# Grouped attention items in a four-layer kernel: the first item's maxima in two slots, the squares on ScalarE, jobs placed at other steps

**Profiler page.** The page is one execution under the profiler, slowest core; times in us unless marked ns, Lnnn a source line. Parts: engine busy times, 40 slices in busy tenths (PEclk is TensorE's granted clock), DMA queues, the critical chain, the costliest instruction groups (busy, mean ns, idle before and its releaser), DMA issues. The chain is left out here.

```text
span 3822.0 us, 69724 instructions
## 1 busy us (share of the span) xinstructions
PE 3542.6 (93%) x27496; PEld 1555.8 (41%) x27496; DVE 2455.8 (64%) x4495; ACT 1698.3 (44%) x2142; POOL 1988.7 (52%) x964
## 2 busy tenths in 40 slices
PE   4989999999987888888999999999999999999997
PEld 1444444444432222223444444444444444444443
DVE  5666666666666787775666666666666666666664
ACT  3434444444444565664444444444444444444443
POOL 3655555555551000025555555555676566656655
PEclk7999999999999999999999999999999999999998
DMA  3000000000000000000000000000000000000000
GB/s 132 10 9 8 3 9 10 8 3 8 8 4 8 1 8 9 1 9 9 1 10 9 9 1 10 10 9 1 10 9 10 1 10 9 9 1 10 3 1 23
DMA packets 47503, 39.44 MB, mean 10 GB/s; under 512 B 2768, under 2 KB 40784, under 8 KB 47184
## 3 DMA queue, kind: packets, MB, share of 16 engines
q1 hardware_dynamic: 47184, 34.99, 2.9%
HBM read 32.88 MB, written 2.10 MB: 9 GB/s over the span
## 5 line engine op out<-in xcount | busy, mean ns | idle before, releaser
L473 POOL TENSOR_TENSOR acc<-acc,pt 128x1024 f32<-128x1024 f32 x576 | 1379.2, 2394 | 262.6 <-ACT pt L945 220.6
L945 ACT ACTIVATE pt<-ps_st 128x1024 f32<-128x1024 f32 x768 | 744.3, 1021 | 649.7 <-PE ps_st L667 649.7
L487 POOL TENSOR_TENSOR o_un<-o_un,rinv 128x512 f32<-128x512 f32 x112 | 141.6, 1264 | 1220.7 <-DVE rinv L1223 1220.7
L1190 DVE CUSTOM_DVE_ANT_0 ps_sm<-ps_sm,bias_m 128x512 f32<-128x512 f32 x760 | 510.8, 713 | 386.6 <-PE ps_sm L632 386.4
L709 PE MATMUL ps_j<-pt,v 128*64 128x512 f32 x3072 | 707.3, 603 | 3.3 <-ACT pt L945 2.0
L1190 DVE CUSTOM_DVE_ANT_0 ps_sm<-ps_sm,bias_m,nmx 128x512 f32<-128x512 f32 x760 | 543.5, 756 | 70.0 <-PE ps_sm L632 60.6
L561 PE MATMUL ps_j<-w_h,ctx_h 128*128 128x128 f16 x3072 | 529.9, 220 | 1.8 <-DVE k_l L1107 0.9
L561 PE MATMUL ps_j<-w_l,ctx_h 128*128 128x128 f16 x3072 | 527.8, 220 | 0.0
L561 PE MATMUL ps_j<-w_h,ctx_l 128*128 128x128 f16 x3072 | 527.8, 220 | 0.0
L1223 DVE RECIPROCAL rinv<-rinv 128x256 f32<-128x256 f32 x224 | 391.3, 1748 | 69.0 <-ACT rinv L950 69.0
L561 PE MATMUL ps_j<-ctx_h,w_h 128*128 128x512 f16 x896 | 342.6, 382 | 30.5 <-DVE w_l L1107 21.4
(11 more groups left out here) (132 smaller groups left out, 4914.8 us busy)
## 6 DMA issues: line engine op xcount, KB each, us to landing
pt<-ctx_t SPq DMA_DIRECT2D x8, 1024.0 KB, 5.4
w_raw<-wk SPq DMA_DIRECT2D x28, 256.0 KB, 2.8
w_raw<-wv SPq DMA_DIRECT2D x24, 256.0 KB, 3.5
wo_raw<-wo SPq DMA_DIRECT2D x28, 128.0 KB, 2.0
w_raw<-wq SPq DMA_DIRECT2D x24, 128.0 KB, 2.9
x<-x_t SPq DMA_DIRECT2D x4, 512.0 KB, 10.9
out_t<-x SPq DMA_DIRECT2D x4, 512.0 KB, 2.8
w_raw<-wq SPq DMA_DIRECT2D x4, 256.0 KB, 3.2
```

The source lines that it names most:

```text
L473: G.tensor_tensor(total, first, pt[:, n % RING, :], ALU.add).then_inc(s_acc, 1)
L487: G.tensor_tensor(o, o, rinv[:], ALU.mult).then_inc(s_o, 1)
L945: A(pt[:, n % RING, :], src.rearrange("p h q -> p (h q)"), ACT.Exp).then_inc(s_exp, 1)
L1190: last = V.tensor_tensor_reduce(out=src[:, h, :], in0=src[:, h, :], in1=bias_m[:, t, half * HALF:(half + 1) * HALF], scale=-1.0, scalar=nm ...
```

**Old kernel.**

| | before |
|---|---|
| time, median of 3 runs | 3823.87 us (3823.28 to 3823.95) |
| the profiled execution's own time | 3823.77 us |
| its span | 3822.0 us |
| mean granted clock of TensorE | 0.984 |
| PE busy | 3542.6 us (93%) |
| PE weight loads busy | 1555.8 us (41%) |
| DVE busy | 2455.8 us (64%) |
| POOL busy | 1988.7 us (52%) |
| ACT busy | 1698.3 us (44%) |

**Reference program.**

```python
def wide(x, ctx, mask_A, mask_B, Wq, Wk, Wv, Wo, bo, tok_A, tok_B):
    q, k, v = heads(x @ Wq), heads(ctx @ Wk), heads(ctx @ Wv)
    logits = einsum('bhqd,bhkd->bhqk', q, k) * 64 ** -0.5
    col_bias[:, tok_A], col_bias[:, tok_B] = -20 * (1 - mask_A), -20 * (1 - mask_B)
    probs = softmax(logits + col_bias)
    return merge(einsum('bhqk,bhkd->bhqd', probs, v)) @ Wo + bo + x
def grouped(x, ctx, wq, wk, wv, wo, norm_w):
    xn = x * rsqrt(mean(x * x, -1) + 1e-5) * norm_w
    q, k, v = groups(xn @ wq), kv_heads(ctx @ wk), kv_heads(ctx @ wv)
    attn = softmax(einsum('bgrtd,bsgd->bgrts', q, k) * 0.25)
    return x + merge(einsum('bgrts,bsgd->btgrd', attn, v)) @ wo
```

**Patch.** Five things are done. The first grouped item's maxima 0 to 7 stay in slot 31 (in ps_sm), and 8 to 15 move to the start of slot 32 (in ps_st). The squares for the RMS norm move from VectorE to ScalarE. In the grouped slots jobs are put at other steps: the second output projection goes into the next slot, the second half of the keys ahead of the first attention, reciprocals and low parts to other places in VectorE's order; the queries of items 32 and 33 go to the end of slots 30 and 31. The last grouped slot has 20 steps and does its last four score units itself, which before were at the head of slot 48. The rows of the token columns are made by one VectorE instruction in each of five slots (8 to 12 and 52 to 56) in place of five in a row (slots 4 and 40).

```diff
         def maxima_in(p, u):
-            return ps_st[:, u % 2] if G0 < p <= G1 else ps_sm[:]
+            late = G0 < p <= G1 or p == G0 and u >= KT
+            return ps_st[:, u % 2] if late else ps_sm[:]
...
-                if rms_batch(s) is not None:
+                if rms_batch(s) is not None and grouped(s):
                     split_x(GROUPED, rms_batch(s))
                 if past:
                     normalize(s - 1)
...
                 if past:
                     output_lo(s - 1)
                 if summing:
-                    for kt in range(3, KT):
+                    add(s, 3)
+                if rms_batch(s) is not None and not grouped(s):
+                    split_x(GROUPED, rms_batch(s))
+                if summing:
+                    for kt in range(4, KT):
                         add(s, kt)
...
-                if p == G0 + 1 and u < 2:
+                if p == G0 and KT <= u < KT + 2:
                     pe.wait_ge(s_exp, units(G0))
                 elif p == G1 + 1 and u == 0:
                     pe.wait_ge(s_exp, units(G1))
-                elif G0 < p <= G1:
+                elif G0 < p <= G1 or p == G0 and u >= KT:
...
+            def first_group_slot():
+
+                s = G0
+                maxima(s, 8)
+                maxima(s, 9)
+                mean_squares(rms_batch(s))
+                maxima(s, 10)
+                attend(s - 1, 1)
+                maxima(s, 11)
+                project_k(s + 2, 0, 0)
+                maxima(s, 12)
+                sums(s - 1)
+                maxima(s, 13)
+                project_k(s + 2, 0, 1)
+                maxima(s, 14)
+                maxima(s, 15)
+
             def group_slot(s):
-                for i in range(16):
-                    if grouped(s + 1):
+                first, last = s == G0, s == G1 - 1
+                if first:
+                    first_group_slot()
+                for i in range(20 if last else 16):
+                    if not last:
                         maxima(s + 1, i)
-                    elif i % 2 == 0:
+                    elif i < 16 and i % 2 == 0:
                         maxima(s + 1, i // 2)
                     if i >= 4:
                         group_scores(s, i - 4)
-                    elif grouped(s - 1):
+                    elif not first:
                         group_scores(s - 1, 12 + i)
-                    if i == 0:
-                        if rms_batch(s) is not None:
-                            mean_squares(rms_batch(s))
-                        if not grouped(s - 1):
-                            attend(s - 1, 1)
-                    if i < 8 and i % 2 == 0 and grouped(s - 1):
+                    if i == 0 and s == G0 + 1:
+                        mean_squares(rms_batch(s))
+                    if i < 8 and i % 2 == 0 and not first:
                         group_attend(s - 1, 4 + i // 2)
-                    if i in (1, 3):
-                        rows_of_maxima(s, i // 2)
+                    if i == 0 and s > G0 + 1:
+                        project_out(s - 2, 1)
+                    if i in (2, 3):
+                        rows_of_maxima(s, i - 2)
                     if i in (5, 6):
-                        project_k(s + 2, 0, i - 5)
-                    if i == 7:
+                        if first:
+                            project_out(s - 1, i - 5)
+                        else:
+                            project_k(s + 2, 0, i - 5)
+                    if i == 7 and not first:
                         sums(s - 1)
+                    if i in (8, 9):
+                        project_k(s + 2, 1, i - 8)
                     if i >= 8 and i % 2 == 0:
                         group_attend(s, i // 2 - 4)
-                    if i in (8, 9):
-                        project_k(s + 2, 1, i - 8)
                     if i == 10:
-                        if has_values(s + 1):
+                        if has_values(s + 1) and not last:
                             project_v(s + 1, 0)
                         if early_bias(s) is not None:
                             bias_matrix(early_bias(s))
                     if i == 11:
                         project_q(s + 2, 0)
-                    if i == 12 and has_values(s + 1):
+                    if i == 12 and has_values(s + 1) and not last:
                         project_v(s + 1, 1)
                     if i == 13 and grouped(s + 2):
                         project_q(s + 2, 1)
-                    if i >= 14:
-                        project_out(s - 1, i - 14)
-                if not grouped(s + 1):
+                    if i == 15 and not first:
+                        project_out(s - 1, 0)
+                    if last and i == 16:
+                        project_out(s - 1, 1)
+                    if last and i == 17:
+                        project_v(s + 1, 0)
+                if last:
+                    group_attend(s, 6)
+                    project_v(s + 1, 1)
                     rows_of_maxima(s + 1, 0)
+                    group_attend(s, 7)
 
             for s in range(-2, N + 1):
                 if grouped(s):
...
                 reaches(act, s_out, 2 * p)
                 A(o_h[:], o_un[:, p % 2, :], ACT.Copy).then_inc(s_o_h, 1)
 
+            def squares(b):
+                act.wait_ge(s_x, 2 * (G0 - B + b) + 2)
+                reaches(act, s_xs, B * GROUPED + b)
+                A(sq[:], of_batch(x32, b), ACT.Square).then_inc(s_sq, 1)
+
...
             def group_slot(s):
-                for i in range(16):
-                    if i == 7 and grouped(s - 1):
+                first, last = s == G0, s == G1 - 1
+                if first:
+                    root_mean_squares(rms_batch(s))
+                    sums_out(s - 1)
+                    keys_hi(s + 2, 0)
+                for i in range(20 if last else 16):
+                    if i == 7 and not first:
                         group_out(s - 1)
-                    if i == 8:
+                    if i == 8 and not first:
                         sums_out(s - 1)
                     if i == 10:
                         keys_hi(s + 2, 1)
                         queries_hi(s + 2, 1)
                     if i >= 4:
                         exponentials(s, i - 4)
-                    elif grouped(s - 1):
+                    elif not first:
                         exponentials(s - 1, 12 + i)
                     if i == 0:
                         columns_of_maxima(s)
-                    if i == 1 and rms_batch(s) is not None:
+                    if i == 1 and s == G0 + 1:
                         root_mean_squares(rms_batch(s))
-                    if i == 7:
+                    if i == (3 if first else 12):
+                        output_hi(s - 1)
+                    if i == 7 and not first:
                         keys_hi(s + 2, 0)
+                    if i == 9 and first:
+                        squares(rms_batch(s + 1))
                     if i == 10:
-                        if has_values(s + 1):
+                        if has_values(s + 1) and not last:
                             values(s + 1, 0)
                         if early_bias(s) is not None:
                             bias_out(early_bias(s))
-                    if i == 11:
-                        output_hi(s - 1)
-                    if i == 12 and has_values(s + 1):
+                    if i == 13 and has_values(s + 1) and not last:
                         values(s + 1, 1)
+                    if i == 18 and last:
+                        values(s + 1, 0)
                 if s % B == 0:
                     weights_hi(set_of(s) + 1)
                     wo_hi(set_of(s))
-                if not grouped(s + 1):
+                if last:
                     columns_of_maxima(s + 1)
+                    values(s + 1, 1)
...
-            def token_rows(w):
+            def token_rows(w, step):
 
                 buf = 1 if w == 1 else 0
                 if w == 1:
                     dve.wait_ge(s_init, 1)
                 elif w == 2:
                     dve.wait_ge(s_st, units(G0))
+                    dve.wait_ge(s_bias, 8)
                     dve.wait_ge(s_xs, 2 * B)
-                    dve.wait_ge(s_bias, 8)
+                if step:
+                    dve.wait_ge(s_tok, 4 * w + step)
 
                 def equal(i):
                     return tok_f[:, w, i:i + 1]
 
-                V.tensor_scalar(own_t, iota[:], equal(0), None, ALU.is_equal)
-                link(V.tensor_scalar(other_t, iota[:], equal(2), None, ALU.is_equal))
-                V.scalar_tensor_tensor(own_t, iota[:], equal(1), own_t, ALU.is_equal, ALU.max)
-                link(V.scalar_tensor_tensor(other_t, iota[:], equal(3), other_t, ALU.is_equal, ALU.max))
-                V.scalar_tensor_tensor(ext_k[:, buf, :], own_t, flag(FLAG_M), other_t, ALU.add, ALU.is_gt
-                                       ).then_inc(s_ext_k, 1)
-                dve.wait_ge(s_ext_k, w + 1)
```

(199 more changed lines are left out.)

5 lines of the change are left out of this document (2 added, 3 removed).

**After the run.** The edit saved 1.9% of the run time.

| | before | after |
|---|---|---|
| median | 3823.70 us (4 runs) | 3753.11 us (4 runs, 3752.37 to 3754.75) |
| ratio | | 0.9814, 95% interval 0.9802 to 0.9826 |
| the profiled execution: time, span | 3823.77, 3822.0 us | 3752.62, 3750.8 us |
| mean granted clock | 0.984 | 0.985 |

The kernel is 1.9% faster, 70.6 us, where 44 us were forecast and 67 us was the edge of the range. The mean clock is 0.984 and 0.985. The busy times of the page of after are those of before within 15 us on every engine; TensorE's fell by 11.4 us for the same 27496 matmuls, so the rest, some 60 us, is waiting that went away.

What follows compares the result with a forecast made beforehand. Small waits in TensorE's in-order queue in the grouped slots and at their edge were taken to bound the kernel; 6 + 20 + 18 + 4 = 48 us off 3823.9 gave near 3776, with new waits 3780 us, range 3757 to 3805.

Steps and rivals of the forecast that it cites:

- in the wide slots TensorE has no gap worth taking: Wide slots: TensorE was taken to have no waiting worth removing there, so no gain was credited.
- the diff acts only there: Claim that the change acts only in the grouped slots and the two at their edge, where neither TensorE nor VectorE is full.
- the forecast's own sum of 48: Total credited saving: 6 + 20 + 18 + 4 = 48 us off 3823.9 us.
- Token rows in five steps: Token rows spread over wide slots fit VectorE's slack, removing a 4.9 us TensorE wait and low clock: about 6 us saved.
- The edge: Before the grouped slots, 1100 to 1220 us: split maxima and squares on ScalarE save 14 us idle, 6 us clock.
- Steady grouped slots: New job order cuts waits for q_l, key halves and rinv, 2.5 us a slot; credited 1.3 us in 14 slots: 18.
- the discount for VectorE's queue: Steady grouped slots: VectorE's queue was expected to give back part of the removed waits, leaving 1.3 us credited per slot.
- The last grouped slot: End of the grouped stretch: this slot runs its final four steps itself, credited with 4 us.
- The way to the other side: Moved maxima lengthen the first grouped slot; delayed exponentials add about 1 us per grouped slot: about 3835 us; slower, chance 0.04.

**Why the prediction was wrong.**

The direction was right (3753.11 us against 3823.70), the size was not: 3780 us with a range from 3757 to 3805 was forecast.

The main cause of the measured outcome is the place of the weights' low parts in VectorE's wide slots. The diff moves the low parts of the next weight set from ahead of the first output addition to behind it. The kernel before with that single move took 3785.35 us against 3826.16 us of before on the same chip, 41 us less of the whole 71; the kernel after with it undone took 3791.92 us, 39 us more. In VectorE's wide slot `add_out(s - 1, 0)` now stands ahead of `weights_lo(set_of(s) + 1)`; the list of five things and the extract of the diff ahead of the prediction leave this move out. Before, TensorE's second output projection waited 1.5 us in every fourth wide slot for the PSUM bank that this addition frees, and 42.6 us over the whole span for additions to `x`.

The step that failed was the first one: that "in the wide slots TensorE has no gap worth taking" and "the diff acts only there", in the grouped stretch. TensorE's busy share is 9 tenths nearly throughout the wide slots. A wait of 1.5 us in one slot of four, of some 32 us each, is 1.2% of the time there and leaves the digit at 9, and there are twenty-one such slots, besides slot 28 with 4.5 us. The lines that move the low parts stand in the wide slots and were put at nothing, and the waits that the prediction prices lie between 1380 and 1530 us; over the whole span TensorE waited 42.6 us, in 39 waits, for `x`. With some 35 us added for that move (what its undoing adds between the traces), the forecast's own sum of 48 would have been 83: too much, because the edge was credited with too much.

Point by point:

- Token rows in five steps: 6 us forecast. With them back in one run the kernel took 3764.17 us, 11 us more, of which the traces show 7.6 in the slots concerned. The one run that was priced, in slot 40 (a wait of 4.9 us), was right by itself: its slot is 5.6 us longer. The other, in slot 4, a wide slot, had a wait of 8.9 us, costs 10.0 us and was left out. The steps were taken as free and cost 0.3 to 1.2 us in each slot that carries one, 4.0 us for five, so that the part priced at 6 us is worth 1.6.
- The edge: 20 us forecast, 5 us found between items 28 and 34, and 4.5 of them are the weights' low parts in slot 28. Slots 30 to 33, the edge proper, take 199.8 us before and 199.7 after. The split of the first grouped item's maxima over two slots was credited with 14 us of idle time and 6 us of clock; with all sixteen back in one slot the kernel took 3757.86 us, 5 us more. The clock did not recover: over these four slots it is 0.94 before and 0.91 after. What took the gain back is in part the normalizing: the diff moves it behind the second reciprocal, where it runs beside GpSimd's additions and takes 9.6 us instead of 3.9; TensorE waits 7.5 and 7.1 us for the maxima behind it. With it put back the kernel took 3746.90 us, 6 us less than after. The prediction left that move out. That VectorE bounds the head of the first grouped slot was said but not priced: TensorE waits 8.7 us there. What else keeps slots 30 to 33 at their old length stays open.
- Steady grouped slots: 18 us forecast, 1.3 us in each of 14. With their old order the kernel took 3779.46 us, 26 us more, 2.0 us in each of 13; TensorE's waits in these 13 slots fell from 5.4 to 3.3 us a slot. The mechanism was right, its waits were mis-sized: those for `ext_q` and the small ones for `q_h` and `x` were not counted, and the discount for VectorE's queue was too large.
- The last grouped slot: 4 us forecast, 4.9 us by the traces, 1.5 of it from the weights' low parts in the slot behind; it was not undone by itself.
- The way to the other side, a new wait of 1 us in each grouped slot behind the exponentials: TensorE's waits for `pt` grew from 16.9 to 24.7 us over the whole run, so something of it is there, at half a microsecond a grouped slot.

The slowed normalizing agrees with the Trainium skill, "SBUF — State Buffer", section "Who interferes with whom": a VectorE instruction with two SBUF inputs contends with a GpSimd instruction that reads SBUF, and whichever comes first holds the port. Both kinds of rows are here: `TENSOR_TENSOR` on two SBUF tiles went from 0.69 to 1.63 us, and the grouped row maxima, which read only PSUM and run beside GpSimd elsewhere, stayed at 1.2 us. The lengths fit the page's rule that the shared port pair is an exclusive lock, each engine waiting for the other's instruction: in slot 30 VectorE's rows end at 1057.86, 1060.35 and 1061.90 us, 0.3 to 0.6 us behind the ends of GpSimd's rows (1057.31, 1060.07 and 1061.36), and GpSimd's addition, which starts inside one of VectorE's rows, takes 2.79 us in place of 2.35.

**What to carry to other kernels.**

Read a diff line by line for what it moves on each engine, and price each move with the waits of the whole span: a queue order that costs 1.5 us in one slot of four can't be seen in busy shares, and such slots (37 us with slot 28) were worth as much as everything else gained in the stretch that looked loose (34 us between items 28 and 49). In an in-order queue, put the short instruction that frees a PSUM bank ahead of a long one that nobody waits for yet. And before moving VectorE work on SBUF tiles, look at what GpSimd does at the new place.

**What the runs showed of the hardware that was not expected.**

Some of VectorE's operations on SBUF tiles take two to six times as long beside GpSimd's additions: 0.69 to 1.63 us and 1.52 us, 0.43 to 2.45 us, and the low part of the output weights 0.42 us alone (slot 5 of before) but 2.61 us in slot 61. There it starts just after an addition of GpSimd and ends 0.3 us behind it:

```profile
2177.52 2.61 DVE L1107 SCALAR_TENSOR_TENSOR wo_l<-wo_raw,wo_h 128x256 f16<-128x256 f32 x1
```

```profile
2177.49 2.35 POOL L473 TENSOR_TENSOR acc<-pt 128x1024 f32<-128x1024 f32 x1 [1.39 <-ACT pt L945]
```

Not all are stretched: the reciprocal takes 1.75 us and the addition to `x`, which reads one tile in PSUM and one in SBUF, 0.68 us, whether GpSimd works or not. GpSimd's addition itself went from 2.35 to 2.79 us where VectorE was ahead of it.

Taking TensorE's waits out at the edge did not raise its granted clock in the slots behind it: with the normalizing put back, TensorE waited 6 us less in slots 30 and 31, and the clock of slots 32 and 33 was 0.89 in place of 0.93. With all sixteen maxima back in slot 31, where it waited longer, it was 0.88. What sets the clock there is not shown.
